# A decoder layer with a routed mixture on one core: two score bank pairs in turn, and the router's vectors in PSUM

### What is the reference?

```python
# x: 32 sequences of 64 tokens, 128 features (2048 tokens in all), float32
x = x + decoder_layer(layernorm(x), ctx, causal mask, padding mask)
x = x + routed_mixture(layernorm(x))

def _mha(xq, xkv, ...):                       # 16 heads of 8 features
    scores = einsum('bhqd,bhkd->bhqk', q, k) / sqrt(8)
    scores = where(mask == 0, NEG, scores)
    out = einsum('bhqk,bhkd->bhqd', softmax(scores), v)
    return _linear(out, wo, bo)

# decoder layer: self attention, layernorm, cross attention, layernorm, relu network of 512, layernorm
scores = sigmoid(x @ Wr)                      # 8 experts
_, idx = top_k(scores + router_bias, 2)
w = take_along_axis(scores, idx); w = w / (sum(w) + 1e-9)
cw = zeros(T, 8).at[arange(T)[:, None], idx].add(w)
hid = silu(x @ Wg[e]) * (x @ Wu[e])           # 4 experts of 64
routed = sum over e < 4 of cw[:, e] * (hid @ Wd[e]) + (cw[:, 4] + cw[:, 6]) * x + cw[:, 7] * relu(x)
out = routed + causal convolution of 4 taps, per feature
```

### Which lines change?

The two bank pairs become `PAIR[0]` and `PAIR[1]`. A unit uses one of them for its scores and then for its transposes, and units take them in turn. A unit's scores wait for the copy of the unit two before. The transposes wait for nothing but their own exponential. On TensorE the calls of a phase's two units stand next to each other more often, and all engines' orders and the lists of spare banks are new. The router's exponentials, scores, sums and an index vector lie in the spare bank of the logits, which is given back when the weights are done and no longer after the exponential; ScalarE copies the index vector there once per group, and two additions become reductions. The mask of self attention is made on GpSimd, its selecting matrix on ScalarE.

```diff
-        S_PAIR = stack.enter_context(nc.psum_tensor("bankS", [P, 2, 512], F32))
-        T_PAIR = stack.enter_context(nc.psum_tensor("bankT", [P, 2, 512], F32))
+        PAIR = [stack.enter_context(nc.psum_tensor(f"bankS{i}", [P, 2, 512], F32)) for i in range(2)]
...
-                "lg": er_ready, "h1": h_ready[1], "gate": sig_ready, "yS": y_ready["S"], "up": hid_ready}
+                "lg": cw_ready, "h1": h_ready[1], "gate": sig_ready, "yS": y_ready["S"], "up": hid_ready}
...
+        def routing(g):
+
+            bank = spare("lg", g)
+            def part(i, n):
+                return bank[:, i:i + PAIRS * n].rearrange("p (a m) -> p a m", m=n)
+            return part(32, NE), part(64, NE), bank[:, 96:96 + PAIRS], bank[:, 128:128 + NE]
...
+            def self_mask():
+                pool.wait_ge(mask_s_loaded, 32)
+                nc.gpsimd.tensor_scalar(neg["S"][:], msk_s[:], 0.0, NEG, ALU.is_equal, ALU.mult).then_inc(mask_ready["S"], 1)
...
-                sc = S_PAIR[:].rearrange("p a (h k) -> p (a h) k", k=SEQ)
+                sc = PAIR[b][:].rearrange("p a (h k) -> p (a h) k", k=SEQ)
...
-                nc.vector.tensor_scalar(score(g), e_r(g), 1.0, None, ALU.add).then_inc(route_step, 1)
+                e_r, score, _, _ = routing(g)
+                nc.vector.tensor_scalar(score, e_r, 1.0, None, ALU.add).then_inc(route_step, 1)
...
-                nc.vector.reciprocal(score(g), score(g)).then_inc(route_step, 1)
+                nc.vector.reciprocal(score, score).then_inc(route_step, 1)
...
-                nc.vector.tensor_tensor(biased(g), score(g), pairs(rb[:]), ALU.add).then_inc(route_step, 1)
+                nc.vector.tensor_tensor(biased(g), score, pairs(rb[:]), ALU.add).then_inc(route_step, 1)
...
+                _, score, wsum, experts = routing(g)
                 link(nc.vector.tensor_tensor(
-                    picks(g), iota8.rearrange("p (a k e) -> p a k e", a=1, k=1).broadcast_to([P, PAIRS, 2, NE]),
+                    picks(g), experts.rearrange("p (a k e) -> p a k e", a=1, k=1).broadcast_to([P, PAIRS, 2, NE]),
...
-                nc.vector.tensor_reduce(out=wsum(g), in_=chosen2(g).rearrange("p a k e -> p a (k e)"), op=ALU.add, axis=AX_X)
-                link(nc.vector.tensor_tensor(chosen(g), chosen2(g)[:, :, 0], chosen2(g)[:, :, 1], ALU.add), 3)
-                link(nc.vector.tensor_scalar(wsum(g), wsum(g), 1e-9, None, ALU.add), 4)
-                link(nc.vector.reciprocal(wsum(g), wsum(g)), 5)
+                nc.vector.tensor_reduce(out=wsum, in_=chosen2(g).rearrange("p a k e -> p a (k e)"), op=ALU.add, axis=AX_X)
+                link(nc.vector.tensor_reduce(out=chosen(g), in_=chosen2(g).rearrange("p a k e -> p a e k"), op=ALU.add, axis=AX_X), 3)
+                link(nc.vector.tensor_scalar(wsum, wsum, 1e-9, None, ALU.add), 4)
+                link(nc.vector.reciprocal(wsum, wsum), 5)
...
-                nc.vector.tensor_tensor(c46(g), cw(g)[:, :, EXP], cw(g)[:, :, EXP + 2], ALU.add).then_inc(cw_ready, 1)
+                nc.vector.tensor_reduce(out=c46(g), in_=cw(g)[:, :, EXP:EXP + 3:2], op=ALU.add, axis=AX_X).then_inc(cw_ready, 1)
...
-            def self_mask():
-                dve.wait_ge(const_loaded, 16)
-                for half in (slice(0, HALF), slice(HALF, P)):
-                    nc.vector.tensor_copy(pick["S"][half].rearrange("p (a q) -> p a q", q=SEQ),
-                                          const[half, half].rearrange("p (a q) -> p a q", a=1).broadcast_to([HALF, 2, SEQ]))
-                dve.wait_ge(mask_s_loaded, 32)
-                nc.vector.tensor_scalar(neg["S"][:], msk_s[:], 0.0, NEG, ALU.is_equal, ALU.mult).then_inc(mask_ready["S"], 1)
...
+            def self_picks():
+                for half in (slice(0, HALF), slice(HALF, P)):
+                    last = nc.scalar.activation(pick["S"][half].rearrange("p (a q) -> p a q", q=SEQ),
+                                                const[half, half].rearrange("p (a q) -> p a q", a=1).broadcast_to([HALF, 2, SEQ]), ACT.Copy)
+                last.then_inc(mask_ready["S"], 1)
...
-                nc.scalar.activation(probT[:, n % 2, :], T_PAIR[:].rearrange("p a c -> p (a c)"),
+                nc.scalar.activation(probT[:, n % 2, :], PAIR[n % 2][:].rearrange("p a c -> p (a c)"),
...
-                nc.scalar.activation(e_r(g).rearrange("p a m -> p (a m)"), psum[:, 0:PAIRS * NE], ACT.Exp,
-                                     scale=-1.0).then_inc(er_ready, 1)
+                nc.scalar.activation(psum[:, 32:32 + PAIRS * NE], psum[:, 0:PAIRS * NE], ACT.Exp, scale=-1.0)
+                nc.scalar.activation(psum[:, 128:128 + NE], iota8, ACT.Copy).then_inc(er_ready, 1)
...
             def scores(ph, rr, g):
                 n, i = NUMBER[ph, g, rr], "SC".index(ph)
-                if n >= 1:
-                    pe.wait_ge(shift_done, n)
+                if n >= 2:
+                    pe.wait_ge(copied, n - 1)
...
             def turn_probs(ph, rr, g):
                 n = NUMBER[ph, g, rr]
                 pe.wait_ge(exp_done, n + 1)
-                if n >= 1:
-                    pe.wait_ge(copied, n)
                 for j in range(8):
-                    last = nc.tensor.transpose(T_PAIR[:, j // 4, (j % 4) * P:(j % 4 + 1) * P],
+                    last = nc.tensor.transpose(PAIR[n % 2][:, j // 4, (j % 4) * P:(j % 4 + 1) * P],
...
-            scores("S", 0, 2)
-            project_k(3)
-            heads_to_fm("S", 0)
-            turn_probs("S", 1, 1)
-            output_product("S", 0)
+            turn_probs("S", 1, 1)
+            scores("S", 0, 2)
             heads("S", 0, 1)
             heads("S", 1, 1)
             scores("S", 1, 2)
```

More of the change, by code:

```diff
@@ L152, in program @@
         convT = ring("convT", "convT", [TOK])
-        e_r, score, biased = (ring(n, "route", [PAIRS, NE]) for n in ("e_r", "score", "biased"))
+        biased = ring("biased", "route", [PAIRS, NE])
         top, topi = ring("top", "route", [PAIRS, 8]), ring("topi", "route", [PAIRS, 8], U32)
@@ L156, in program @@
         chosen, cw = ring("chosen", "route", [PAIRS, NE]), ring("cw", "route", [PAIRS, NE])
-        wsum, c46 = ring("wsum", "route", [PAIRS]), ring("c46", "route", [PAIRS])
+        c46 = ring("c46", "route", [PAIRS])
         th, sig, hid = (ring(n, "hid", [PAIRS * EXP * INNER]) for n in ("th", "sig", "hid"))
@@ L499, in _ @@
             clear_values(0)
+            self_mask()
+            residual_biases()
+            residual_self(0)
+            zero_keys(1)
             scales("pre", 2)
+            clear_values(1)
+            zero_keys(2)
             scales("pre", 3)
[L502 to L505, removed]
+            clear_values(2)
             residual_self(1)
+            zero_keys(3)
+            residual_self(2)
             scales("pre", 4)
-            zero_keys(2)
@@ L522, in _ @@
+            residual_self(4)
             roots("S", 2)
+            residual("C", "S", row("g1"), res1_b[:], 1)
             shifts("S", 2)
             roots("C", 0)
+            plus_bias(0)
+            clear_taps()
             shifts("C", 0)
-            plus_bias(0)
-            residual_self(4)
             roots("S", 3)
-            residual("C", "S", row("g1"), res1_b[:], 1)
-            clear_taps()
+            residual("C", "S", row("g1"), res1_b[:], 2)
+            scales("pre", 7)
@@ L531, in _ @@
             shifts("S", 3)
             roots("C", 1)
+            shifts("C", 1)
             roots("S", 4)
-            shifts("C", 1)
+            residual("3", "C", row("g2"), res2_b[:], 0)
             shifts("S", 4)
-            residual("C", "S", row("g1"), res1_b[:], 2)
+            residual_self(5)
+            roots("3", 0)
             roots("C", 2)
+            shifts("3", 0)
+            layer_output(0)
+            scales("4", 0)
+            residual("3", "C", row("g2"), res2_b[:], 1)
@@ L538, in _ @@
+            plus_bias(1)
+            shifts("C", 2)
             residual("C", "S", row("g1"), res1_b[:], 3)
-            shifts("C", 2)
-            residual_self(5)
+            roots("3", 1)
+            roots("S", 5)
             residual_self(6)
[L542 to L545, removed]
             residual_self(7)
-            roots("S", 5)
-            shifts("3", 0)
@@ L549, in _ @@
             shifts("S", 5)
-            residual("3", "C", row("g2"), res2_b[:], 2)
             roots("C", 3)
[L552 to L555, removed]
+            shifts("C", 3)
+            residual("C", "S", row("g1"), res1_b[:], 4)
             shifts("3", 1)
             plus_bias(2)
+            residual("C", "S", row("g1"), res1_b[:], 5)
+            residual("3", "C", row("g2"), res2_b[:], 2)
+            roots("S", 6)
@@ L558, in _ @@
+            add_taps(0)
             layer_output(1)
+            roots("3", 2)
+            residual("3", "C", row("g2"), res2_b[:], 3)
+            shifts("3", 2)
             shifts("S", 6)
[L560 to L564, removed]
-            roots("C", 4)
```

(308 more changed lines are left out.)

495 lines of the change are left out of this document (227 added, 268 removed), and 35 rows, old and new, of the table SPARE.

### What does the profiler show before the change?

One profiled execution on the slowest core, in us unless ns is written; L12 is line 12 of the kernel. 1 busy time (PEld: TensorE's weight loads), 2 busy tenths in 40 slices (PEclk: granted clock), 3 DMA queues, 4 the chain that ended last, 5 costly groups with the idle time before them and its releaser, 6 DMA issues.

```text
span 261.6 us, 7207 instructions
## 1 busy us (share of the span) xinstructions
PE 229.0 (88%) x2602; PEld 194.2 (74%) x2602; DVE 191.6 (73%) x492; ACT 181.4 (69%) x355; POOL 147.2 (56%) x292
## 2 busy tenths in 40 slices
PE   1889899999999999999999899989799898885963
PEld 1766787877888788886888788679679687764752
DVE  1467687884897567775659839989977867798981
ACT  5547675785658976658846678788599569769670
POOL 7785102560237005030466837959697899987775
PEclk9999999999999999999999979999999999998699
DMA  6621103004300101000000000000000000000001
GB/s 168 204 68 38 29 25 93 14 24 136 81 18 8 28 24 29 3 3 0 19 26 0 3 0 5 0 3 4 0 3 20 4 0 24 1 20 21 0 23 60
DMA packets 16950, 8.01 MB, mean 31 GB/s; under 512 B 4500, under 2 KB 16660, under 8 KB 16916
## 3 DMA queue, kind: packets, MB, share of 16 engines
q1 hardware_dynamic: 15796, 7.06, 9.6%
q10 hardware_dynamic: 1120, 0.50, 0.7%
HBM read 4.40 MB, written 1.05 MB: 21 GB/s over the span
## 4 chain that ended last, share of the span: by engine, by line
DVE 26%; PE 25%; issue 13%; POOL 12%; SPq 9%; ACT 9%; DMA 3%; ACTq 1%; POOLq 0%; DVEq 0%
SPq L280 9%; DVE rowmax L642 5%; PE bankT L1425 4%; PE bankM L1550 3%; PE bankM L1488 3%; PE bankS L1414 3%; PE bankM L1457 2%; PE bankO L1445 2%; PE bankM L1540 2%; DVE prob L646 1%; DVE chosen L728 1%; ACT tapped L1123 1%; ACT prob L1012 1%; DVE picks L721 1%; DMA ctx_sb<-ctx 1%
## 5 line engine op out<-in xcount | busy, mean ns | idle before, releaser
L642 DVE TENSOR_REDUCE rowmax<-bankS 128x16 f32<-128x1024 f32 x32 | 38.9, 1216 | 20.2 <-PE bankS L1414 20.1
L1012 ACT ACTIVATE prob<-prob 128x1024 f32<-128x1024 f32 x32 | 33.6, 1056 | 16.5 <-DVE prob L646 16.4
L646 DVE TENSOR_TENSOR prob<-bankS,rowmax 128x1024 f32<-128x1024 f32 x32 | 39.2, 1225 | 2.3 <-PE bankT L1425 1.3
L1019 ACT ACTIVATE probT<-bankT 128x1024 f32<-128x1024 f32 x32 | 32.7, 1020 | 8.3 <-PE bankT L1425 8.2
L1425 PE MATMUL bankT<-const,prob 128*128 128x128 f32 x256 | 33.8, 275 | 1.3 <-ACT probT L1019 0.8
L1445 PEld LDWEIGHTS bankO<-vbd,probT 128*64 128x64 f32 x1024 | 31.4, 138 | 4.8 <-issue 4.2
L1445 PE MATMUL bankO<-vbd,probT 128*64 128x18 f32 x1024 | 33.0, 211 | 0.8 <-ACT probT L1019 0.8
L1425 PEld LDWEIGHTS bankT<-const,prob 128*128 128x128 f32 x256 | 28.5, 142 | 4.9 <-issue 3.5
L1573 PE MATMUL bankM<-wgu_sb,z4T 128*128 128x256 f32 x64 | 17.7, 403 | 3.0 <-DVE y_out L753 1.1
L439 POOL TENSOR_TENSOR root_C<-mv_C,const 128x2 f32<-128x2 f32 x8 | 5.6, 706 | 23.8 <-DVE mv_C L663 23.7
L439 POOL TENSOR_TENSOR root_S<-mv_S,const 128x2 f32<-128x2 f32 x8 | 5.6, 704 | 23.2 <-DVE mv_S L663 23.1
(11 more groups left out here) (156 smaller groups left out, 571.2 us busy)
## 6 DMA issues: line engine op xcount, KB each, us to landing
ka<-kT SPq DMA_DIRECT2D x120, 16.0 KB, 1.8
x_all<-x SPq DMA_DIRECT2D x8, 128.0 KB, 3.0
ctx_sb<-ctx SPq DMA_DIRECT2D x8, 128.0 KB, 3.3
out<-y_out SPq DMA_DIRECT2D x8, 128.0 KB, 1.8
rows<-rows_d SPq DMA_DIRECT2D x1, 640.0 KB, 4.4
w_sb<-w SPq DMA_DIRECT2D x2, 256.0 KB, 3.0
const<-const_d ACTq DMA_DIRECT2D x1, 136.0 KB, 2.8
ka<-kT ACTq DMA_DIRECT2D x8, 16.0 KB, 2.1
```

The lines of the kernel that those rows point to most:

```text
L642: nc.vector.tensor_reduce(out=rowmax[:, b, :], in_=sc, op=ALU.max, axis=AX_X).then_inc(max_done, 1)
L646: nc.vector.tensor_tensor(prob[:, b, :].rearrange("p (h k) -> p h k", k=SEQ), sc, rowmax[:, b, :].rearrange("p (h k) -> p h k", k=1).broad ...
L1012: nc.scalar.activation(prob[:, n % 2, :], prob[:, n % 2, :], ACT.Exp).then_inc(exp_done, 1)
L1019: nc.scalar.activation(probT[:, n % 2, :], T_PAIR[:].rearrange("p a c -> p (a c)"), ACT.Copy).then_inc(copied, 1)
```

### How fast was the old version?

| What | us |
|---|---|
| median of 3 runs | 262.11 |
| profiled execution: time, span | 263.43, 261.6 |
| TensorE matmul busy | 229.0 (88%) |
| VectorE busy | 191.6 (73%) |
| ScalarE busy | 181.4 (69%) |
| GpSimd busy | 147.2 (56%) |
| row maximum, one of 32 | 1.216 |
| subtraction, one of 32 | 1.225 |
| exponential, one of 32 | 1.056 |
| copy of the transposed unit, one of 32 | 1.020 |
| VectorE idle before the row maxima, all 32 | 20.2 |

### What happened to the run time?

| What | before | after |
|---|---|---|
| median, us | 262.02 | 248.76 (248.48 to 251.67, 4 runs) |
| profiled execution: time, span | 263.43, 261.6 | 248.48, 246.7 |
| TensorE busy; idle in the span | 229.0; 32.6 | 222.3; 24.4 |
| VectorE busy | 191.6 | 173.0 |
| mean granted clock of TensorE | 0.978 | 0.993 |

A forecast was written before the change was run, and what follows sets the result against it. TensorE was taken as close to full, its 229 us barely changing, so gains come from its gaps: 262.1 - 1.1 - 1.6 - 2.1 + 0.5, about 257.8 us, forecast as 258, between 251 and 264.

The forecast's parts named there:

- The third term: Router's small operations on VectorE: an estimated 0.53 us less per group, counted for the last four groups, about 2.1 us gained.
- The first term: Self mask leaves VectorE, so TensorE's 1.1 us wait for it before the first scores should go.
- The second term: Two bank pairs remove TensorE's waits for the previous unit's subtraction (0.8 us) and previous copy (0.8 us): 1.6 us.
- The cost set against them: ScalarE's added copies, two at the start and one per group, taken as 0.5 us on the path.
- The price for the longer-held bank: Spare bank held by the router until its weights are done, named as counting against the gains, without its own size.
- The rival: Bank pairs reopen only after their unit's copy; 0.2 us lost at each of 32 units, about 266 us; chance slower 0.22.

### Why was the prediction wrong?

258 us was forecast, and 248.76 us was measured. The direction was right, and so was, in kind, the third of the three gains that were added up: the router's small operations on VectorE get shorter. The step that failed is the size of this term, 2.1 us, where VectorE got 15.3 us back and putting that time in again cost 14.3 us. The other two gains brought nothing that can be seen, so the right direction does not speak for them.

**The main cause.** The router's small operations on VectorE got shorter, from 3.95 to 2.03 us per group of tokens, 15.3 us in all, because they no longer wait for GpSimd: `picks` (32 elements) had taken up to 1.30 us behind a GpSimd operation and 0.19 us where it began just ahead of one; with one input in PSUM it takes 0.17 to 0.19 us. In the kernel before, half of the 64 executions of eight such operations took 0.32 us or more and ended with a GpSimd operation; what they took above the 0.18 us of the others adds up to 15.4 us. With the vectors put back in SBUF, and the orders, bank pairs and mask as changed, the kernel took 263.85 us (median; 259.53 to 268.25) instead of 248.76. With the vectors left in PSUM and about 2 us of idle reductions per group put back on VectorE, it took 263.06, ratio to the kernel before 1.0017 (0.997 to 1.0064).

**The third term** took the router's gain as 0.53 us per group, counted only in the last four groups: 2.1 us. Per group it was 1.92 us, 3.6 times as much. Two of eleven operations had been counted, and their new length had been bounded by a reciprocal of 346 ns, where 182 and 177 were measured. And all eight groups count, not four: with the time put back, 5.9 of the 13.4 us that the router's last result comes later have gathered by the fourth group. In the old orders too, turning two of the router's additions into reductions (3.3 us of VectorE by their means) made the kernel faster by 2.2 us (ratio 0.9916, 0.9894 to 0.9938). The clue had been in the page: a 16-element addition took 584 ns in the mean and 167 ns at its shortest, beside 285 ns for a statistic of 128 elements. The forecast set no cause against these 584 ns.

**How it reaches the end, though VectorE is 70% busy.** VectorE runs in a fixed order, and TensorE's order waits for the router's end and for what stands behind the router. With the time put back, its waits for the router's last result are 7.7 us against 3.5 in the kernel after; with the vectors in SBUF, where the bank is given back early, it waits 10.5 us for two results that follow the router on VectorE (`o_tm` and `sig`), against 1.9. Against the kernel after, the one with the time put back has 6.9 us more of TensorE idle (31.3 against 24.4) and 7.3 us more of TensorE busy with the same 2602 matmuls (229.6 against 222.3). Most of the second half goes with the clock: the mean granted clock is 0.967 against 0.993, which makes an estimated 6.0 us of 222.3. The kernel before shows how that goes (stretches of 2 us: busy TensorE, weight loads, VectorE, ScalarE, GpSimd, then granted clock, DMA share and GB/s):

```profile
150.00:152.00 2.00, 0.95 (x6) 0.98 (x7) 0.37 (x1) 1.38 (x4) 0.82 (x2) 0.83 0.00 0
152.00:154.00 2.00, 2.00 (x11) 2.00 (x11) 0.80 (x2) 2.00 (x4) 1.21 (x2) 0.50 0.00 0
...
230.00:232.00 2.00, 1.05 (x6) 0.59 (x4) 1.86 (x9) 1.07 (x4) 1.08 (x4) 1.00 0.00 0
...
236.00:238.00 2.00, 0.19 (x2) 0.20 (x2) 1.97 (x4) 1.94 (x6) 1.73 (x5) 1.00 0.22 70
238.00:240.00 2.00, 1.20 (x7) 0.86 (x6) 1.86 (x6) 1.95 (x6) 1.63 (x2) 1.00 0.00 0
240.00:242.00 2.00, 1.73 (x10) 1.63 (x9) 1.25 (x5) 1.71 (x5) 1.38 (x2) 0.52 0.00 0
242.00:244.00 2.00, 1.87 (x11) 1.81 (x10) 1.90 (x5) 1.46 (x4) 1.92 (x3) 0.50 0.00 0
244.00:246.00 2.00, 2.00 (x10) 1.91 (x10) 1.86 (x8) 2.00 (x7) 1.92 (x3) 0.50 0.00 0
```

TensorE was busy 0.95 of 2 us from 150, and 1.39 of 4 us from 236; behind each it ran at 0.50, the lower level of 1.2 GHz. Not every gap had this behind it: from 230 it was busy 1.05 of 2 us, and the clock stayed at 1.00 for the next 8 us. After the change only one such place is left, from 222 to 228 us. So a gap can cost twice, and a sum that prices only the wait can be too small. The prediction had taken TensorE's total of 229 us as all but fixed, with gains from its gaps alone; that step failed too. The total fell to 222.3 us, 6.7 of the 14.9 us by which the span got shorter. The mean clock, 0.978 before and 0.993 after, accounts for an estimated 3.5 us of it, and the rest stays open.

**The first term**, 1.1 us for the self mask: the wait is gone, but the first row maximum starts at 20.88 us instead of 20.47. TensorE did other work ahead of the first scores, and waits 0.42 us for the keys' DMA before the second unit's.

**The second term**, 1.6 us for the two bank waits: both are gone, but the 25th of 32 row maxima starts at 143.49 us instead of 142.82, so no time had been won there. The lead is 6.4 us at the 31st, where router work has come in between; with the router back in SBUF it is 1.3 us there and 4.4 us at the 32nd, and at the end of the span (261.6 us in both profiles) nothing of it is left. All of the new orders, bank pairs and the mask, with the router in SBUF, took 263.85 us in the median. What the pairs do is to carry the new order: with one pair for scores and one for transposes that order took 333.12 us in its one run.

**The cost set against them**, 0.5 us for ScalarE's added copies, was not measured by itself. They take 2.0 us of ScalarE in all (eight of 179 ns, two of 300), and no run leaves them out.

**The price for the longer-held bank** was seen, but not as a cost that depends on the orders. In the old order, with the weights worked out directly behind the best two, the router in PSUM made the kernel 13.8 us slower (286.65 against 272.9), 23.2 us of TensorE's waits being for the router's end, where the kernel compared with it has none. The rival, that TensorE would stop at pairs that are given back later, did not happen: no wait for such a copy is left in the list of its waits.

### What carries over to other kernels?

When an operation of a few elements has a mean far above its neighbours', look in the timeline for the GpSimd operation it ends with; giving it one input in PSUM (637 to 182 ns here), or making it a reduction with one input (584 to 177 ns), took the wait away. Price such a chain over every place where it runs, and look whether TensorE's clock falls behind the gaps that it makes. Vectors in a PSUM bank hold that bank longer, so look first who follows in it: the same step was worth 11 us or more in one order and cost 14 in another.

### What did the runs show of the hardware that was not expected?

- A VectorE operation of 2 to 32 elements with two inputs in SBUF, or an addition of a constant there, took 0.14 to 1.30 us. The long half, 0.32 us and more, all ended with a GpSimd operation of 256 or 512 elements (0.72 to 1.28 us each) that had begun no later; the same operations with one input in PSUM stayed between 0.16 and 0.19 us.
- Under a GpSimd operation that raises two elements per partition to a power in 0.70 us, such operations did not wait: five ran in 0.17 to 0.19 us inside one.
- Time on an engine that is 70% busy reached the end almost one for one in the changed kernel: 13.9 us more of VectorE's busy time, 14.3 us more of the median. In the kernel before, 3.9 us less of it gave 2.2 us.
- Moving eight of the router's calls in VectorE's fixed order, with no work added, cost 10.9 us.
